# The last two tiles' LayerNorm and logits moved into self-attention, with routing as one pass

**Profile.** One profiled execution on the slowest core, in us unless ns is written; L12 is line 12 of the kernel. 1 busy time (PEld: TensorE's weight loads), 2 busy tenths in 40 slices (PEclk: granted clock), 3 DMA queues, 4 the chain that ended last, 5 costly groups with the idle time before them and its releaser, 6 DMA issues. The chain is left out here.

```text
span 1056.1 us, 15811 instructions
## 1 busy us (share of the span) xinstructions
PE 1006.7 (95%) x5804; PEld 842.0 (80%) x5805; DVE 621.4 (59%) x1068; ACT 388.7 (37%) x731; POOL 332.9 (32%) x257
## 2 busy tenths in 40 slices
PE   9899999998899999999999999789999999999997
PEld 8888888887478878787887877678888888888886
DVE  3747777788845533655638367762556727457261
ACT  3346666676323201211202012331534515534241
POOL 0248585864100000000000000281266534356262
PEclk9789999999999999999999999699999999999999
DMA  9503333349642131111100003771357444757200
GB/s 339 153 2 101 105 117 100 102 131 260 209 159 80 40 97 52 41 50 40 51 33 8 1 11 130 259 242 70 118 190 255 164 164 140 244 189 250 71 24 27
DMA packets 76455, 127.28 MB, mean 121 GB/s; under 512 B 12679, under 2 KB 25703, under 8 KB 75376
## 3 DMA queue, kind: packets, MB, share of 16 engines
q1 hardware_dynamic: 70480, 111.85, 32.2%
q0 software_dynamic: 4880, 12.59, 3.7%
q10 hardware_dynamic: 1040, 2.10, 0.6%
HBM read 112.03 MB, written 17.89 MB: 123 GB/s over the span
## 5 line engine op out<-in xcount | busy, mean ns | idle before, releaser
L66 PE MATMUL f_up<-f_w_hi,f_xT_lo 128*128 128x512 f32 x320 | 128.9, 403 | 1.4 <-DVE f_xT_lo L61 1.4
L68 PE MATMUL f_up<-f_w_hi,f_xT_hi 128*128 128x512 f32 x320 | 125.7, 393 | 0.0
L67 PE MATMUL f_up<-f_w_lo,f_xT_hi 128*128 128x512 f32 x320 | 125.3, 391 | 0.0
L1354 DVE TENSOR_TENSOR f_w_lo<-f_raw,f_w_hi 128x1024 fp32r<-128x1024 f32 (+1 forms) x59 | 106.5, 1835 | 3.1 <-issue 1.9
L1354 POOL TENSOR_TENSOR f_w_lo<-f_raw,f_w_hi 128x2048 fp32r<-128x2048 f32 x18 | 98.3, 5484 | 29.9 <-ACT f_w_hi L1450 29.9
L1450 ACT CAST f_w_hi<-f_raw 128x2048 fp32r<-128x2048 f32 x48 | 91.8, 1915 | 37.4 <-PE f_up L68 18.3
L1063 POOL COPY s_v<-s_v_all 128x1024 f32<-128x1024 f32 x4 | 4.2, 1044 | 300.3 <-PE s_ring L68 300.3
L633 ACT ACTIVATE x_attn<-x_score,x_negmax 128x257 f32<-128x257 f32 x128 | 59.1, 475 | 47.3 <-DVE x_negmax L661 47.3
L66 PEld LDWEIGHTS f_up<-f_w_hi,f_xT_lo 128*128 128x128 f32 x320 | 60.6, 189 | 13.0 <-DVE f_xT_lo L61 1.6
L68 PEld LDWEIGHTS f_up<-f_w_hi,f_xT_hi 128*128 128x128 f32 x320 | 60.4, 189 | 13.0
L67 PEld LDWEIGHTS f_up<-f_w_lo,f_xT_hi 128*128 128x128 f32 x320 | 60.7, 190 | 11.5
(11 more groups left out here) (309 smaller groups left out, 2502.1 us busy)
## 6 DMA issues: line engine op xcount, KB each, us to landing
f_raw<-in_w SPq DMA_DIRECT2D x32, 1024.0 KB, 5.2
f_raw<-in_ffn_wo SPq DMA_DIRECT2D x16, 1024.0 KB, 7.4
ctx_out<-ctx_tile SPq DMA_DIRECT2D x32, 256.0 KB, 3.7
o_raw<-ctx_out SPq DMA_DIRECT2D x8, 1024.0 KB, 4.9
x_more_end<-last_key_weights SPq DMA_DIRECT2D x22, 256.0 KB, 3.4
p_wq<-in_Wq SPq DMA_DIRECT2D x4, 1024.0 KB, 10.1
x_raw<-in_ctx SPq DMA_DIRECT2D x32, 128.0 KB, 3.4
o_wo<-in_Wo SPq DMA_DIRECT2D x16, 256.0 KB, 5.6
```

Source lines behind the costliest of these rows:

```text
L66: nc.tensor.matmul(out, lhs_lo, rhs_hi, start=first, stop=False)
L67: nc.tensor.matmul(out, lhs_hi, rhs_lo, start=False, stop=False)
L68: return nc.tensor.matmul(out, lhs_hi, rhs_hi, start=False, stop=last)
L1354: return engine.tensor_tensor(w_lo[:, p, at], raw[:, p, at], w_hi[:, p, at].bitcast(F32), ALU.subtract)
```

**Timings so far.**

| | before |
|---|---|
| time, median of 3 | 1059.2 us |
| profiled execution | 1057.91 us, span 1056.1 us |
| TensorE busy | 1006.7 us, 95% |
| VectorE busy | 621.4 us, 59% |
| ScalarE busy | 388.7 us, 37% |
| GpSimd busy | 332.9 us, 32% |
| granted TensorE clock, mean | 0.982 |
| 1 MB piece of up weights, issue to landing | 5.2 us |

**Reference program.**

```python
def _layernorm(x, axis=-1, eps=1e-05):
    m = jnp.mean(x, axis=axis, keepdims=True)
    v = jnp.var(x, axis=axis, keepdims=True)
    return (x - m) / jnp.sqrt(v + eps)
...
    logits = jnp.einsum('td,de->te', x, gate_w)
    top_logits, top_idx = jax.lax.top_k(logits, K)
    top_w = jax.nn.softmax(top_logits, axis=-1)
    cw = jnp.zeros((T, E), dtype=x.dtype).at[jnp.arange(T)[:, None], top_idx].add(top_w)
    out = jnp.zeros_like(x)
    for e in range(E):
        h = jax.nn.silu(x @ w0[e]) * (x @ w1[e])
        out = out + cw[:, e:e + 1] * (h @ wo[e])
...
    x = x + _L0_xattn_ref(_layernorm(x, axis=-1), ...)
    x = x + _L0_attn_ref(_layernorm(x, axis=-1), ...)
    x = x + _L0_ffn_ref(_layernorm(x, axis=-1), ...)
```

**Modification.** Tiles 6 and 7 get LayerNorm, transposes, the store of their rows and logits inside self-attention, as the other six had. Choosing, ranks and placing handle eight tiles in one pass instead of six and two; the one-hot matrices are written in two halves, and TensorE turns each half into lists as it comes. The six weight pieces are all asked for at the block's start. The low part of the first piece is written by VectorE in two halves, one behind placing and one behind the ids, instead of by GpSimd. The matmuls on zeros go from 4 and 16 to 12 and 28.

```diff
-        steps += [("var", 0, 4), ("out", j, 4), ("pow", 0, 4), ("out", j, 5), ("var", 4, AHEAD), ("rows", 0), ("rows", 1), ("out", j, 6)]
-        steps += [("pow", 4, AHEAD), ("logit", 0), ("logit", 1), ("rows", 2), ("rows", 3), ("out", j, 7), ("rows", 4), ("logit", 2), ("rows", 5), ("logit", 3)]
-        steps += [("logit", 4), ("logit", 5)]
+        steps += [("var", 0, 4), ("out", j, 4), ("pow", 0, 4), ("out", j, 5), ("var", 4, 6), ("rows", 0), ("rows", 1), ("out", j, 6)]
+        steps += [("pow", 4, 6), ("logit", 0), ("logit", 1), ("rows", 2), ("rows", 3), ("out", j, 7), ("var", 6, 8), ("pow", 6, 8)]
+        steps += [("rows", 4), ("logit", 2), ("rows", 5), ("logit", 3), ("logit", 4), ("logit", 5), ("rows", 6), ("rows", 7), ("logit", 6), ("logit", 7)]
...
-                for t in range(4, AHEAD):
+                for t in range(4, 6):
                     store_rows(t)
                 store_x(7)
+                for t in range(6, NT):
+                    store_rows(t)
...
-                for p in range(3):
+                for p in range(PIECES):
                     load(0, p)
-                for t in range(AHEAD, NT):
-                    sp.wait_ge(xn_done, t - AHEAD + 1)
-                    sp.dma_start(sh.xn_dram[t * P:(t + 1) * P], xn[:, t - AHEAD]).then_inc(xn_out, 16)
-                load(0, 3)
-                load(0, 4)
-                sp.wait_ge(turned, NT - AHEAD)
-                sp.wait_ge(xn_out, 16 * (NT - AHEAD))
-                load(0, 5)
...
-                lo(0, 0)
                 pool.wait_ge(ids_done, 1)
-                pool.wait_ge(xn_out, 16 * (NT - AHEAD))
...
-                ln.take_root(act, AHEAD, NT)
-                for t in range(AHEAD, NT):
-                    act.wait_ge(turned, t - AHEAD + 1)
-                    if t >= AHEAD + 2:
-                        act.wait_ge(logits_ready, t - 1)
-                    nc.scalar.copy(xnT[:, t % 2], up[t % 4][:, :].rearrange("p (c t) -> p c t", c=DCH)).then_inc(copied, 1)
                 hi(0, 0)
-                for a, (t0, t1) in enumerate(GROUPS):
-                    act.wait_ge(gap_done, a + 1)
-                    nc.scalar.activation(ratio[:, t0:t1], gap[:, t0:t1], ACT.Exp).then_inc(ratio_done, 1)
-                    if a == 0:
-                        hi(0, 1)
+                act.wait_ge(gap_done, 1)
+                nc.scalar.activation(ratio[:, :], gap[:, :], ACT.Exp).then_inc(ratio_done, 1)
+                hi(0, 1)
                 hi(0, 2)
...
-                def choose(a):
-                    t0, t1 = GROUPS[a]
-                    ts, n = slice(t0, t1), t1 - t0
-                    dve.wait_ge(logits_ready, t1)
-                    then(v.tensor_copy(logit[:, ts].rearrange("p t e -> p (t e)"), lg[a][:, 0:n * E]))
-                    for t in range(t0, t1):
+                def choose():
+                    dve.wait_ge(logits_ready, NT)
+                    then(v.tensor_copy(logit[:, :].rearrange("p t e -> p (t e)"), lg[:, 0:NT * E]))
+                    for t in range(NT):
                         largest = v.max(top[:, t], logit[:, t])
                     then(largest)
-                    v.tensor_tensor(gap[:, ts], top[:, ts, 1], top[:, ts, 0], ALU.subtract).then_inc(gap_done, 1)
-                    for t in range(t0, t1):
+                    v.tensor_tensor(gap[:, :], top[:, :, 1], top[:, :, 0], ALU.subtract).then_inc(gap_done, 1)
+                    for t in range(NT):
                         at = v.max_index(top_at[:, t], top[:, t], logit[:, t])
                     then(at)
-                    then(v.tensor_copy(chosen[:, ts], top_at[:, ts, 0:2]))
-                    hot = one_hot[:, ts].rearrange("p t k e -> p (t k) e")
-                    then(v.tensor_tensor(hot, iota_e.unsqueeze(1).to_broadcast([P, 2 * n, E]),
-                                         chosen[:, ts].rearrange("p t k -> p (t k)").unsqueeze(2).to_broadcast([P, 2 * n, E]), ALU.is_equal))
-                    then(v.tensor_tensor(both[:, ts], one_hot[:, ts, 0], one_hot[:, ts, 1], ALU.add))
-                    for t in range(t0, t1):
+                    then(v.tensor_copy(chosen[:, :], top_at[:, :, 0:2]))
+                    hot = one_hot[:, :].rearrange("p t k e -> p (t k) e")
+                    then(v.tensor_tensor(hot, iota_e.unsqueeze(1).to_broadcast([P, KT, E]),
+                                         chosen[:, :].rearrange("p t k -> p (t k)").unsqueeze(2).to_broadcast([P, KT, E]), ALU.is_equal))
+                    then(v.tensor_tensor(both[:, :], one_hot[:, :, 0], one_hot[:, :, 1], ALU.add))
+                    for t in range(NT):
                         sum_ = v.tensor_tensor(earlier[:, t + 1], earlier[:, t], both[:, t], ALU.add)
-                        if t + 1 < t1:
+                        if t + 1 < NT:
                             then(sum_)
                     sum_.then_inc(both_done, 1)
 
-                def find_place(a):
-                    t0, t1 = GROUPS[a]
-                    ts, ks, n = slice(t0, t1), slice(2 * t0, 2 * t1), t1 - t0
-
+                def find_place():
                     def flat(x):
-                        return x[:, ts].rearrange("p t k -> p (t k)")
+                        return x[:, :].rearrange("p t k -> p (t k)")
 
                     def over(x, width):
-                        return x.unsqueeze(2).to_broadcast([P, 2 * n, width])
-
-                    dve.wait_ge(ratio_done, a + 1)
-                    then(v.tensor_scalar_add(den[:, ts], ratio[:, ts], 1.0))
-                    then(v.reciprocal(share[:, ts, 0], den[:, ts]))
-                    then(v.tensor_tensor(share[:, ts, 1], ratio[:, ts], share[:, ts, 0], ALU.mult))
-                    dve.wait_ge(ranks_ready, a + 1)
+                        return x.unsqueeze(2).to_broadcast([P, KT, width])
+
+                    dve.wait_ge(ratio_done, 1)
+                    then(v.tensor_scalar_add(den[:, :], ratio[:, :], 1.0))
+                    then(v.reciprocal(share[:, :, 0], den[:, :]))
+                    then(v.tensor_tensor(share[:, :, 1], ratio[:, :], share[:, :, 0], ALU.mult))
+                    dve.wait_ge(ranks_ready, 1)
                     dve.wait_ge(x_out, 16 * NT)
-                    then(v.tensor_tensor(place[:, ts], rk[a][:, 0:n * E].rearrange("p (t e) -> p t e", e=E),
-                                         region.unsqueeze(1).to_broadcast([P, n, E]), ALU.add))
-                    then(v.tensor_tensor(pick[:, ts], one_hot[:, ts], place[:, ts].unsqueeze(2).to_broadcast([P, n, 2, E]), ALU.mult))
-                    then(v.tensor_reduce(flat(slot), pick[:, ts].rearrange("p t k e -> p (t k) e"), AX, ALU.add))
+                    then(v.tensor_tensor(place[:, :], rk[:, 0:NT * E].rearrange("p (t e) -> p t e", e=E),
+                                         region.unsqueeze(1).to_broadcast([P, NT, E]), ALU.add))
+                    then(v.tensor_tensor(pick[:, :], one_hot[:, :], place[:, :].unsqueeze(2).to_broadcast([P, NT, 2, E]), ALU.mult))
+                    then(v.tensor_reduce(flat(slot), pick[:, :].rearrange("p t k e -> p (t k) e"), AX, ALU.add))
                     then(v.tensor_copy(flat(slot_int), flat(slot)))
                     then(v.tensor_scalar(flat(part), flat(slot_int), P - 1, None, ALU.bitwise_and))
                     then(v.tensor_tensor(flat(column), flat(slot), flat(part), ALU.subtract))
-                    then(v.tensor_tensor(to_col[:, ks], iota_c.unsqueeze(1).to_broadcast([P, 2 * n, COLS]), over(flat(column), COLS), ALU.is_equal))
-                    v.tensor_tensor(to_part[:, ks], iota_p.unsqueeze(1).to_broadcast([P, 2 * n, P]), over(flat(part), P), ALU.is_equal)
-                    v.tensor_tensor(to_row[:, ks, 0], to_col[:, ks], over(token[:, ks], COLS), ALU.mult)
-                    v.tensor_tensor(to_row[:, ks, 1], to_col[:, ks], over(flat(share), COLS), ALU.mult).then_inc(placed, 1)
+                    then(v.tensor_tensor(to_col[:, :], iota_c.unsqueeze(1).to_broadcast([P, KT, COLS]), over(flat(column), COLS), ALU.is_equal))
+                    half = KT // 2
+                    for ks in (slice(0, half), slice(half, KT)):
+                        def of(x, width):
+                            return x[:, ks].unsqueeze(2).to_broadcast([P, half, width])
+                        v.tensor_tensor(to_row[:, ks, 0], to_col[:, ks], of(token, COLS), ALU.mult)
+                        v.tensor_tensor(to_row[:, ks, 1], to_col[:, ks], of(flat(share), COLS), ALU.mult)
+                        v.tensor_tensor(to_part[:, ks], iota_p.unsqueeze(1).to_broadcast([P, half, P]), of(flat(part), P), ALU.is_equal).then_inc(placed, 1)
...
-                ln.variance(dve, AHEAD, NT)
-                ln.power(dve, AHEAD, NT)
-                for t in range(AHEAD, NT):
-                    ln.apply(t, xn[:, t - AHEAD], sh.x[:, t]).then_inc(xn_done, 1)
                 dve.wait_ge(const_in, 48)
                 then(v.memset(earlier[:, 0], 0.0))
-                choose(0)
```

(69 more changed lines are left out.)

**Forecast.** TensorE bounds the kernel outside the join, where a VectorE, ScalarE and gather chain sets the first expert product. 3.4 - 0.7 - 0.6 = 2.1 us less, 1.9 kept: 1057.3 us, range 1054.3 to 1060.3.

**Effect.** The kernel needs nearly the same time, 0.22% more.

The changed kernel took 1059.91 us in the median of 20 runs (1055.94 to 1063.79), the kernel before 1058.43 us in 20 runs (1054.83 to 1061.37). The ratio is 1.0022, 95% interval 1.0011 to 1.0032: by this ratio about 2.3 us slower (the two medians lie 1.5 us apart), where 1.9 us less was forecast. The profiled executions took 1058.85 us (span 1057.0) and 1057.91 us (span 1056.1).

A forecast was written before the change was run, and what follows sets the result against it.

The forecast's parts named there:

- The likeliest class, within 0.3%: Whole kernel: time within 0.3% of the kernel before, chance 0.64; faster by over 0.3% had 0.28, slower 0.08.
- I put TensorE's last logit at 664.1 us instead of 661.1: End of self-attention: logits of tiles 6 and 7, about 0.9 us a tile, open the experts' block 3 us later.
- The exponential behind the first piece: ScalarE in the join: first piece lands near 669.7, conversion through exponential 3.42 us, shares start at 673.1 instead of 674.45.
- Placing in one pass: Join, after the shares: about 8.1 us instead of 10.1, nine short steps fewer, ending at 681.2 instead of 684.6.
- The one-hot products: TensorE behind placing: last half has eight pairs instead of four, which gives back 0.7 us of the gain.
- The half split behind the ids: VectorE before the first activation split: uses up its 0.63 us of slack and delays that split by 0.6 us.
- The removed stall: VectorE in the join: the 3.13 us two-element step, as long as GpSimd split the first piece, goes away.
- The rival: Ahead of the one-hot products: 28 idle matmuls at low clock take 10.7 us, time 1060.1 us; slower had 0.08.

**Why the prediction was wrong.**

The forecast was 1.9 us less (1057.3 us against 1059.2); measured was a ratio of 1.0022, about 2.3 us more. It worked out the join, the stretch from VectorE's last addition in self-attention to its split of the experts' first activations, as a chain and summed the links: the opening of the experts' block, the shares (the weights of each token's two experts), placing (slots and one-hot matrices), the one-hot products that give the ids (lists of row numbers), and the gather. The likeliest class, within 0.3%, held, but the direction was wrong.

**The main cause of the outcome.** Moving LayerNorm, transposes and logits of tiles 6 and 7 into self-attention made the experts' block open 10.67 us behind VectorE's last addition instead of 4.66 us, 6.01 us later, and the routing that follows started its shares only 4.41 us sooner after the opening. That is 1.60 us of the 1.71 us by which the join grew; the rest nearly cancels (placing 1.93 us shorter, the products 0.88 us and the link from the ids to the gathered rows 1.17 us longer). The move did not make the work cheaper: the transposes and logits took 1.94 and 3.58 us behind the opening, and 1.95 and 3.55 us ahead of it, at 1.2 GHz in both places. But behind the opening they ran while VectorE chose the experts of the first six tiles, and ahead of it the whole block waited for them. With the two tiles put back into the experts' block, and the matmuls on zeros ahead of the products at 16 instead of 28, the shares started 17.68 us behind the addition instead of 19.21 (17.61 before), the join took 36.86 us instead of 37.37, and the kernel 1.0011 times the time before (0.9997 to 1.0025). So the largest part of the change bought nothing. What is left between the 35.66 us of before and the 36.86 us of that run is mainly one link: from the ids to the gathered rows 6.47 us instead of 5.34. The pieces are from single traces, and the openings of four traces with the same end of self-attention differed by up to 1 us; that the join is shorter with the tiles put back is therefore not shown. That having them in self-attention did not gain 1 us is: with the tiles put back the join would then be 38.4 us or more (37.37 + 1).

**The step that failed: "I put TensorE's last logit at 664.1 us instead of 661.1".** By this the experts' block would open 3 us later. The 3 us were priced from logits at 2.4 GHz, 0.9 us a tile. In the changed kernel the clock falls to 1.2 GHz in the window from 660 us, while only small matmuls run, and the logits of tiles 6 and 7 take 3.55 us instead of 1.9, their transposes 1.95 instead of 1.03, and the 16 logits matmuls of the tiles ahead of them 2.25 us instead of 1.8 (24 took 2.74 us before): by these rows an estimated 3.0 us, which is the miss. The opening moved by 6.0 us. The price could have been read from the trace of before, where the same work took 1.94 and 3.58 us. That it is the clock was shown by strewing 14 wide matmuls among the small ones: the clock stayed at 2.4 GHz, the logits took 0.95 to 1.03 us a tile, and the block opened at 10.69 us although TensorE had an estimated 3.2 us of work more (14 times the 0.23 us from one wide matmul to the next). The 0.28 us that TensorE idled shortly before the fall does not explain it: with the tiles put back the clock fell from 1.0 to 0.5 as well, in the windows from 660.5 us on, among logits that TensorE ran without a gap.

**The exponential behind the first piece held.** The forecast had the shares 8.6 us behind the opening (673.1 - 664.5), the landing of the piece, its conversion and the exponential in series; it was 8.54. The forecast takes this order for new, and it was not: in the kernel before, too, the conversion (666.70 us) ran ahead of the exponential (669.91 us). But there the piece had been asked for 6.0 us sooner behind the addition, and VectorE was still choosing. That this order costs something was shown by putting the exponential ahead of the conversion: the shares then started 4.79 us behind the opening and the ratio was 1.0004 (0.9988 to 1.0019, which overlaps 1.0011 to 1.0032), though behind it 2.0 us of the 3.75 were lost again, 1.6 of them in placing and the products, where matmuls on zeros held TensorE.

**Placing in one pass held in size.** Forecast 8.1 us, measured 8.21, against 10.14. But waiting for all eight tiles takes away what choosing and ranking six of them early had hidden. With the tiles put back and one pass kept, opening to reading the product takes 24.10 us (12.71 + 8.98 + 2.41), before 24.34 (12.95 + 10.14 + 1.25): 0.2 us in all.

**The one-hot products held.** Forecast 0.7 us given back, measured 0.88.

**The half split behind the ids was sized too small, for another reason.** The forecast counted only VectorE's work, 0.6 us. The measured delay is 1.17 us in the link from the ids to the gathered rows: GpSimd's copy of 128 row numbers took 1.25 us instead of 0.19, since VectorE's half split of 1.22 us had started 0.01 us ahead of it. VectorE still idled 0.58 us ahead of the split of the activations, so its slack was not what ran out. With both halves ahead of the ids the copy took 0.19 us again, the link 5.35 us, and the ratio was 1.0009 (0.9996 to 1.0021). The Trainium skill, SBUF — State Buffer, section Who interferes with whom, says that a VectorE instruction with two inputs in SBUF contends with a GpSimd instruction that reads SBUF, and that the one issued later blocks fully; the trace agrees, with 1.25 us against 0.19.

**The removed stall held.** The 3.13 us of a two-element step beside GpSimd's split are gone. With that split given back to GpSimd, a step of eight elements lasted 3.18 us and the kernel took 1.0056 times the time before.

**The rival did not come.** Slower was to come from the 28 matmuls on zeros ahead of the one-hot products, at the low clock, 10.7 us. In the trace they took 6.63 us, at 2.4 GHz, and TensorE waited 2.14 us behind them. With tiles 6 and 7 put back and 28 kept they did take 9.15 us, ended 1.5 us behind placing, and the ratio was 1.0028.

The sum: the opening was 3.0 us worse than forecast, the half split 0.6 us, placing and the product 0.2 us. Together they turn the 2.1 us less of the sum into the 1.7 us more of the traces. The 0.6 us between 1.7 and the timed 2.3 is within the interval, 1.2 to 3.4 us.

What stays open: whether some executions of the changed kernel have TensorE at 1.2 GHz in the one-hot products, as with wide matmuls strewn in, where it idled 3.50 us ahead of them and they took 6.38 us, and with the first piece split by GpSimd, 5.01 and 5.71 us, instead of 4.1. Its profiled execution, 1058.85 us, is faster than its median.

**What to carry to other kernels.**

Price a long run of small matmuls (transposes, a gate of 8 columns) behind the last wide one at the low clock, even if TensorE's timeline has no gap: here the first of them, up to 660 us, still ran at 2.4 GHz, and what came behind them at 1.2. Look first at what the same work took where it stood: 1.94 and 3.58 us. Work moved ahead of a block's opening delays all that starts at the opening, here the first weight load: the move pays only if the chain behind it shrinks by more. Place a filler of VectorE by what the other engines do in that microsecond: half a split of 1.22 us, set beside a GpSimd copy of 0.19 us, cost 1.06 us on the path.

**What the runs showed of the hardware.**

- TensorE at 2.00 busy of 2.00 us fell from 2.4 to 1.2 GHz while it ran transposes and 8-column logits; two matmuls of 512 columns between each two such groups kept it at 2.4 GHz. Where it fell differed between four kernels with the same end of self-attention, one trace of each: the 16 logits matmuls of tiles 4 and 5 took 1.95, 2.25, 2.93 and 2.94 us.
- Beside GpSimd's split, VectorE steps differed. In the kernel before, a MAX8 of two tiles took 0.24 us at 669.80 us while that split ran (668.68 to 673.19 us), and the subtraction behind it took 3.13 us. An addition of a constant to eight elements was also held, for 3.18 us, with one tensor as input.
- The first 1 MB piece landed 5.08 us after the opening in the changed kernel and 6.44 us in the run with wide matmuls, with the same loads asked for at the opening.
